# Causal mask for the row maxima of attention: a VectorE add-and-reduce in place of a TensorE matmul

## The edit

The matmul that added the mask in `most` is gone. The mask tile grows from 128 to 512 columns, 384 zeros and then the 128x128 triangle, so that its last w columns fit a strip of w keys. VectorE adds it to the strip, multiplies by -1 and takes the minimum in one operation (`tensor_tensor_reduce`), which also writes the whole product back to the PSUM bank. This operation has one accumulator for each row, so the two 256-wide strips that one reduce took together now take two operations. The mask matmul in `weight` stays.

```diff
-        self.mask = ar.take([128])
+        self.mask = ar.take([512])
...
-        e.dma_start(self.mask, d["mask"]).then_inc(s["d_w"], 16)
+        e.dma_start(self.mask[:, 384:512], d["mask"]).then_inc(s["d_w"], 16)
...
-                e.matmul(o[:, at:at + w], stack(0, q)[:, h8, i * 128:w], stack(1, q)[:, h8, 0:w], start=True, stop=False)
-                ins = e.matmul(o[:, at + i * 128:at + w], m.identb, m.maskb, start=False, stop=True)
+                ins = e.matmul(o[:, at:at + w], stack(0, q)[:, h8, i * 128:w], stack(1, q)[:, h8, 0:w], start=True, stop=True)
             ins.then_inc(s["sc"], 1)
...
-            e.tensor_copy(m.maskb, self.mask).then_inc(s["ready"], 1)
+            e.memset(self.mask[:, 0:384], 0.0)
+            e.tensor_copy(m.maskb, self.mask[:, 384:512]).then_inc(s["ready"], 1)
...
-            parts = self.parts_of(u)
-            h8 = 4 * (q % 2) + parts[0][0]
-            if u % 5 == 2:
-                ins = e.tensor_reduce(nm[:, 1, h8:h8 + 2], x.rearrange("p (a b) -> p a b", a=2), AX.X, ALU.max, negate=True)
-            else:
-                for _, i, at in parts:
-                    ins = e.tensor_reduce(nm[:, i, h8:h8 + 1], x[:, at:at + (i + 1) * 128], AX.X, ALU.max, negate=True)
+            if n == 0:
+                e.wait_ge(s["ready"], 2)
+            for h, i, at in self.parts_of(u):
+                w, h8 = (i + 1) * 128, 4 * (q % 2) + h
+                ins = e.tensor_tensor_reduce(x[:, at:at + w], x[:, at:at + w], self.mask[:, 512 - w:512], -1.0, 3e38, ALU.add,
+                                             ALU.min, nm[:, i, h8:h8 + 1])
             ins.then_inc(s["max"], 1)
```

## The computation

```python
# 8 sequences, T = 512, n_head = 16, D = 16
scores = jnp.einsum('bqhd,bkhd->bhqk', q, k) / jnp.sqrt(jnp.float32(D))
causal = jnp.tril(jnp.ones((T, T), dtype=bool))
scores = jnp.where(causal, scores, jnp.float32(-1e+30))
p = jax.nn.softmax(scores, axis=-1)
y = jnp.einsum('bhqk,bkhd->bqhd', p, v).reshape(B, T, C)
```

## Baseline

| | |
|---|---|
| Time, median of 3 runs | 3179.27 us (3177.42 to 3181.41) |
| Span of the profiled execution | 3174.1 us |
| TensorE matmuls (PE) busy | 2724.3 us (86%), 13591 instructions |
| VectorE (DVE) busy | 2160.0 us (68%), 3854 instructions |
| ScalarE (ACT) busy | 1618.9 us (51%) |
| Reduces of line 1529 | 384, 182.8 us, 508 ns each |
| `most` runs | from about 1037 to 1617 us of the span |

### Profiler output for the unedited kernel

How to read it: one execution, slowest core, us unless ns; L and a number is a source line. 1 busy time by engine, 2 the same in 40 slices (tenths; PEclk the granted TensorE clock), 3 DMA queues, 4 the chain that set the end, 5 groups by cost and what they waited for, 6 DMA issues and landing times.

```text
span 3174.1 us, 40169 instructions
## 1 busy us (share of the span) xinstructions
PE 2724.3 (86%) x13591; PEld 1657.4 (52%) x13654; DVE 2160.0 (68%) x3854; ACT 1618.9 (51%) x2421; POOL 1047.2 (33%) x714
## 2 busy tenths in 40 slices
PE   7778887887765699999986999966989988999999
PEld 4445554454553355555554666644444445666666
DVE  1688898888886677777633222227999985777776
ACT  3778778777872245555541111127798881112111
POOL 0788887888892222111101000012212100100000
PEclk9899999999867899999998999987999998999999
DMA  3587887788884665545605000020000002000000
GB/s 114 117 171 146 180 174 157 156 173 172 154 189 91 185 176 101 81 86 88 93 16 187 24 22 24 19 56 7 14 8 11 4 1 61 7 14 7 7 7 14
DMA packets 122344, 262.93 MB, mean 83 GB/s; under 512 B 14784, under 2 KB 76992, under 8 KB 120480
## 3 DMA queue, kind: packets, MB, share of 16 engines
q0 software_dynamic: 28000, 134.89, 20.8%
q1 hardware_dynamic: 94144, 125.47, 17.2%
HBM read 135.40 MB, written 131.20 MB: 84 GB/s over the span
## 4 chain that ended last, share of the span: by engine, by line
PE 48%; issue 7%; ACT 6%; DVE 5%; DMA 1%; SPq 0%; POOL 0%; POOLq 0%; ACTq 0%; DVEq 0%
PE PS L2375 7%; PE PS L1677 6%; PE PS L2393 6%; PE PS L1971 3%; PE PS L1699 3%; ACT Z L2113 2%; PE PS L1340 2%; PE PS L2013 2%; PE PS L1319 2%; PE PS L1322 2%; PE PS L1267 2%; PE PS L1297 2%; PE PS L1366 1%; PE PS L2031 1%; PE PS L1272 1%
## 5 line engine op out<-in xcount | busy, mean ns | idle before, releaser
L856 POOL TENSOR_TENSOR Z<-Z 128x1024 f32<-128x1024 f32 x256 | 643.8, 2712 | 124.9 <-DVE Z L757 77.9
L764 DVE TENSOR_TENSOR_SCAN Z<-PS,Z 128x1024 f32<-128x1024 f32 x256 | 576.5, 2275 | 20.7 <-ACT PS L684 11.1
L535 PE MATMUL PS<-Z 128*128 128x128 f32 x2048 | 305.2, 295 | 117.0 <-DVE Z L764 46.6
L535 PEld LDWEIGHTS PS<-Z 128*128 128x128 f32 x2048 | 251.4, 152 | 250.3 <-issue 85.1
L684 ACT ACTIVATE PS<-Z 128x511 f32<-128x511 f32 x512 | 333.2, 689 | 63.8 <-DVE Z L764 62.2
L1436 ACT ACTIVATE Z<-PS 128x512 f32<-128x512 f32 x320 | 189.2, 597 | 266.7 <-PE PS L1322 262.3
L2426 ACT ACTIVATE Z<-PS 128x512 f32<-128x512 f32 x144 | 86.0, 597 | 414.0 <-PE PS L2375 414.0
L696 ACT ACTIVATE Z<-PS,Z 128x512 f32<-128x512 f32 x378 | 246.4, 685 | 75.6 <-PE PS L535 67.2
L2375 PE MATMUL PS<-Z 128*128 128x512 f32 x576 | 274.0, 601 | 7.9 <-DVE Z L2508 7.1
L1529 DVE TENSOR_REDUCE Z<-PS 128x1 f32<-128x512 f32 (+2 forms) x384 | 182.8, 508 | 119.8 <-PE PS L1298 116.2
L2113 ACT ACTIVATE Z<-Z 128x2048 f32<-128x2048 f32 x128 | 251.2, 1998 | 25.4 <-PE PS L2013 12.9
(11 more groups left out here) (293 smaller groups left out, 4895.3 us busy)
## 6 DMA issues: line engine op xcount, KB each, us to landing
sums<-Z POOLq DMA_DIRECT2D x112, 768.0 KB, 7.9
Z<-rows_b SPq DMA_DIRECT2D x128, 256.0 KB, 4.7
Z<-scr SPq DMA_DIRECT2D x256, 128.0 KB, 5.5
rows_n<-in_L_ffn_expert_wv POOLq DMA_DIRECT2D x32, 528.0 KB, 7.5
scr<-Z SPq DMA_DIRECT2D x32, 384.0 KB
Z<-Z POOLq DMA_DIRECT2D x14, 768.0 KB, 7.2
Z<-in_L_ffn_expert_wv SPq DMA_DIRECT2D x4, 2048.0 KB, 14.9
Z<-sums SPq DMA_DIRECT2D x7, 768.0 KB, 6.2
```

The lines of the kernel that those rows point to most:

```text
L535: ins = e.transpose(self.turned[i % 2][:, c * 128:(c + 1) * 128], self.h(k, c // 2)[:, c % 2, i * 128:(i + 1) * 128], ident)
L764: e.tensor_tensor_scan(h, a, h, 0.0, ALU.mult, ALU.add).then_inc(s["scan"], 1)
L856: e.tensor_tensor(self.h(k, f), self.du[b % 2][:, 2 * f:2 * f + 2, :], b3(self.Bs[k % 2], 1, [128, 2, 512]), ALU.mult).then_inc(s["hin"], 1)
```

## Timing with the edit

Change in run time: -0.43%.

The changed kernel took 3166.23 us (median of 20 runs, 3156.2 to 3179.7), the kernel before 3179.4 us in 20 runs beside it: ratio 0.9957, 95% interval 0.9948 to 0.9967. That is 13.7 us faster (10.5 to 16.5), 0.43%. The profiled execution has a span of 3162.8 us.

What follows compares the result with a forecast made beforehand. The prediction took TensorE to bound the attention stage, with VectorE keeping slack. From 3179 us it took off 27 for the mask matmuls and added 6 to 10 for VectorE, about 3161; it forecast 3162 us, range 3142 to 3212.

Steps and rivals of the forecast that it cites:

- TensorE sets the pace in the attention stage.: Attention stage, 575 us: TensorE's matmuls are busy 516 us at nearly the full clock, VectorE 403 us.
- A mask matmul takes 0.05 us of TensorE's stream, 26 to 28 us in all.: Attention stage: 512 pipelined mask matmuls go, the next starting 0.05 us after one; TensorE's stream shortens 26 to 28 us.
- Nearly all of that lies on the path.: Attention stage: nearly all of the 26 to 28 us off TensorE's stream lies on the path that sets the end.
- The fused operation runs at the reduce's rate, VectorE goes from 403 to about 430 us.: VectorE, attention stage: same rate, about 135 ns for 128 columns; busy from 403 to about 430 of 560 us.
- The prediction's 15 us for it: VectorE: reading out the accumulator may add some tens of ns to each of 512 operations, estimated 15 us more.
- The rival, an operation twice as slow: VectorE: scan-like fused operation adds 180 us, bounds the stage, about 3210 us; chance of slower by over 0.2%: 0.28.
- 4 to 8 us of VectorE's added time show: Attention stage: of 25 us added to VectorE, 4 to 8 us would show in the time.
- the mechanism given, longer waits for the bank: Attention stage: VectorE frees a bank later, so TensorE's waits grow; 4 to 8 us would show.
- The 36 us of idle time that the reduces end: Ahead of the score matmuls: TensorE idle time ended by VectorE's reduces, 36 us, some 16% of the reduces' busy time.
- the prediction's own proportion: Attention stage: idle that the reduces end is some 16% of their busy time, applied to VectorE's 25 us added.
- The matmul term: TensorE, attention stage: 512 mask matmuls removed, 27 us taken off in the sum.
- the VectorE term of 6 to 10 us: Attention stage: the part of VectorE's dearer operation that shows, 6 to 10 us added in the sum.

## Review

### Why the prediction was right in direction and range, and where its sum was off

The change makes the kernel 13.7 us faster (ratio 0.9957, 0.9948 to 0.9967). The cause is the 512 mask matmuls that TensorE no longer runs, in a stage that TensorE bounds for most of its length. With these matmuls left out alone, VectorE unchanged, the kernel was 16.5 us faster than before (11.1 to 21.6; medians 3160.8 and 3181.0 us). VectorE's dearer operation gives a small part back: alone, with the matmuls kept, it cost 4.8 us (1.0 to 8.3).

- *"TensorE sets the pace in the attention stage."* Right for the middle of it. There a sequence takes 74.8 us before, 72.0 without the mask matmul and 77.6 with it doubled, while VectorE's fused operation leaves it at 74.9. Not right for the first 140 us, in which TensorE often waits for VectorE and DMA (busy 18.9 of 30 us in one window).
- *"A mask matmul takes 0.05 us of TensorE's stream, 26 to 28 us in all."* Right as busy time: 64 matmuls less took 3.54 us off it, 55 ns each, and all 512 took 26.1 us off the stage. The Trainium skill has two figures in "TensorE: Matmul & The Clock Gate", section "Back-to-back issue gap": an isolated gap of columns/2.4 + 2.5 ns at the full clock, an estimate of 56 ns for 128 columns, and about 81 ns in a stream of weight loads and matmuls. This kernel is such a stream and shows 55 ns at a granted clock of 1.00; the measurement decides.
- *"Nearly all of that lies on the path."* This is the step that failed. Of 26 to 28 us some 16.5 us (11.1 to 21.6) reached the time. Doubling the mask matmul cost 18.8 us (13.0 to 24.5), so a matmul is worth about 0.035 us of time in either direction. In an undisturbed sequence of mid-stage 2.9 of 3.5 us are gained; the rest turns into waits of TensorE for ScalarE and VectorE that were there already and grow by 0.7 us. In some sequences a new hole of 1 to 2 us opens ahead of a pair's first score matmul, and six sequences together gain 15.9 of about 21 us. Of some 6.9 us in the first 140 us the trace without the matmul gains 2.9, that of the changed kernel 6.6; there the share stays open.
- *"The fused operation runs at the reduce's rate, VectorE goes from 403 to about 430 us."* Right: 432 us in the same window, 700 ns against 686 for 512 columns. The accumulator's 139 ns runs beside the next operation and so costs less than its length. The prediction's 15 us for it rested on no row; together with the split of the paired reduces and the larger step of the 128-column strips (332 ns against 281) the fused operation came to some 27 us of busy time over the stage (405.0 us before, 431.9 with the mask matmul kept), where 25 were forecast. The rival, an operation twice as slow, did not come.
- *"4 to 8 us of VectorE's added time show"* (the sum then took 6 to 10). Right that little shows: 4.8 us alone (1.0 to 8.3). VectorE has slack: a further small reduce in each of the 320 units, 54 us of its time, cost 2.9 us (-1.6 to 7.3) placed behind the release of the bank and 7.0 us (3.5 to 10.5) ahead of it. But the mechanism given, longer waits for the bank, is far smaller, as its size came from a misread row. The 36 us of idle time that the reduces end are those of the weight loads (PEld). The score and mask matmuls themselves waited 9.0 us for the reduces in the stage before, most of it here (us in all, times, longest):

```profile
PE PS L1297 <- DVE Z L1529: 6.7, 10, 1.6
```

By the prediction's own proportion that gives an estimate of 1 us, and the traces show about as much: 9.5 us of such waits with the fused operation and the matmul kept, 10.4 us in the changed kernel. That 4 to 8 us holds the measured 4.8 us is luck; where these arise is open (below).

The sum said 3161 us, the forecast 3162 us, and 3166 us were measured. The matmul term was 10 us too large, and the VectorE term of 6 to 10 us was 1 to 5 us too large the other way. That the forecast is only 4 us off is in part luck: two errors of opposite sign, and runs that scatter.

Open: where the 4.8 us of the fused operation alone arise. In its trace the stage is no longer than before (578.3 us against 579.6), and its mid-stage periods are the same; the cost is seen in the timed runs alone, and the traced execution was the fastest of its 12 (3173.4 us, median 3183.6). The changed kernel's six periods take 5.9 us more than those with plain reduces and no matmul (428.5 against 422.6), so it may show more once TensorE's stream is shorter; one trace of each does not settle it.

### What to carry to other kernels

Price a matmul by what a removal takes off the engine's busy time (here 55 ns, not the 220 ns of its record), then discount it by the waits that remain: here, with TensorE busy 94% of the middle of the stage, a fifth to a quarter of the saving there went into waits. Moving work from the engine that bounds to one with a quarter of its time free paid here, with an operation that kept the old one's rate. Compare starts, or the engine's busy time, and not summed durations: both the accumulator read and a small added reduce run in part beside their neighbours.

### What the runs showed that was not expected

Thirteen per cent more VectorE time (54 us on the stage's 405) hardly matters to a loop that seems tightly coupled to it. With two banks in turn, and with a small reduce ahead of those of each of 320 units that made them start 0.2 us later, the kernel got 7.0 us slower (3.5 to 10.5), where 54 us would be the full price. Within its intervals the matmul's price was the same up and down: 16.5 us for leaving 512 out, 18.8 us for adding 512, some 0.6 and 0.7 of TensorE's busy time for them.
